# A fused Flamingo block: Gram correction moved between two splits of ctx, last output product by column halves

## The diff under test

On VectorE, the split that makes the low part of ctx of batch 1 is a function of one tile, and the correction of batch 0's Gram matrix and the group deviations stand between its two calls instead of behind both. The last of the 32 output products (tile 1, columns 512 to 1023 of batch 7) is made as two products of 256 columns in two PSUM banks, each with its own addition and its own store.

```diff
--- before.py
+++ after.py
@@ -192,6 +192,10 @@
             t, h = divmod(k, NH)
             return t, slice(h * HALF, (h + 1) * HALF)
 
+        def last_columns(i):
+
+            return slice(D - HALF + i * HALF // 2, D - HALF + (i + 1) * HALF // 2)
+
 
 
         def u_tiles(n):
@@ -336,10 +340,16 @@
                 store(b, 1)
             for k in range(USES):
                 t, cols = use(k)
+                if k == USES - 1:
+                    break
                 sp.wait_ge(out_added, per_use(NB - 1, k))
                 sp.dma_start(out[NB - 1, t][:, cols], uw[(NB - 1) % 2][:, t, cols]).then_inc(stored[t], 16)
+            for i in range(2):
+                sp.wait_ge(out_added, per_use(NB - 1, USES - 1) + i)
+                sp.dma_start(out[NB - 1, T - 1][:, last_columns(i)],
+                             uw[(NB - 1) % 2][:, T - 1, last_columns(i)]).then_inc(stored[T - 1], 16)
             for t in range(T):
-                sp.wait_ge(stored[t], 16 * (NB - 1 + NH))
+                sp.wait_ge(stored[t], 16 * (NB - 1 + NH + t))
 
         @block.gpsimd
         def _(pool):
@@ -914,6 +924,18 @@
                 dve.scalar_tensor_tensor(uw[n % 2][:, t, cols], w_ps[k][:, :], tg2[:, 0:1], uw[n % 2][:, t, cols],
                                          ALU.mult, ALU.add).then_inc(out_added, 1)
 
+            def last_add(i):
+                at = slice(i * HALF // 2, (i + 1) * HALF // 2)
+                dve.wait_ge(out_done, per_use(NB - 1, USES - 1) + i)
+                rows = uw[(NB - 1) % 2][:, T - 1, last_columns(i)]
+                dve.scalar_tensor_tensor(rows, (z_ps[0], w_ps[USES - 1])[i][:, at], tg2[:, 0:1], rows,
+                                         ALU.mult, ALU.add).then_inc(out_added, 1)
+
+            def second_c_low(t):
+                dve.wait_ge(c_hi_s, per_tile(1, t))
+                dve.tensor_tensor(c_lo[:, t, :], c_sb[1][:, t, :], c_hi[:, t, :].bitcast(f32),
+                                  ALU.subtract).then_inc(c_lo_s, 1)
+
             step(dve.memset(group_mean[:, :], 0.0))
             settle()
             for g in range(GPT):
@@ -931,12 +953,10 @@
             dve.tensor_tensor(Wu_lo[:, :, :], Wu_first[:, :, :], Wu_hi[:, :, :].bitcast(f32),
                               ALU.subtract).then_inc(wu_lo_s, 1)
             u_statistics(0)
-            for t in range(T):
-                dve.wait_ge(c_hi_s, per_tile(1, t))
-                dve.tensor_tensor(c_lo[:, t, :], c_sb[1][:, t, :], c_hi[:, t, :].bitcast(f32),
-                                  ALU.subtract).then_inc(c_lo_s, 1)
+            second_c_low(0)
             gram_fix(0)
             group_deviation(0)
+            second_c_low(1)
             dve.wait_ge(router_hi_s, 1)
             dve.tensor_tensor(A_lo[:, :, NN:ZC], t_ps[0][:, :].rearrange("p (k e) -> p k e", k=KD),
                               A_hi[:, :, NN:ZC].bitcast(f32), ALU.subtract).then_inc(router_lo_s, 1)
@@ -1042,8 +1062,10 @@
             gate(1, NB - 1)
             add_out(0, NB - 1)
             zT_low(1, NB - 1)
-            for k in range(1, USES):
+            for k in range(1, USES - 1):
                 add_out(k, NB - 1)
+            for i in range(2):
+                last_add(i)
 
         @block.tensor
         def _(pe):
@@ -1250,6 +1272,18 @@
                     last = pe.matmul(w_ps[k][:, :], zT_lo[:, t, j * P:(j + 1) * P], B_hi[:, j, cols], start=False,
                                      stop=(j == KN - 1))
                 last.then_inc(out_done, 1)
+
+            def last_out():
+
+                for i in range(2):
+                    bank = (z_ps[0], w_ps[USES - 1])[i][:, i * HALF // 2:(i + 1) * HALF // 2]
+                    for j in range(KN):
+                        row = slice(j * P, j * P + P)
+                        for z, w in ((zT_hi, B_hi), (zT_hi, B_lo), (zT_lo, B_hi)):
+                            last = pe.matmul(bank, z[:, T - 1, row], w[:, j, last_columns(i)],
+                                             start=(j == 0 and z is zT_hi and w is B_hi),
+                                             stop=(j == KN - 1 and z is zT_lo))
+                    last.then_inc(out_done, 1)
 
             def keep_busy(times):
 
@@ -1335,7 +1369,7 @@
             out_product(0, last_n)
             out_product(1, last_n, {2: lambda: zT(1, last_n)})
             out_product(2, last_n)
-            out_product(3, last_n)
+            last_out()
 
 
 def kernel(**inputs):
```

## What the kernel has to compute

```python
def attention(inp_q, inp_k, inp_v, Wt, Wp, Wg, Wz, gn_w, gn_b):      # q = layernorm(x), k = v = ctx
    t = jnp.einsum('oc,bcd->bod', Wt, inp_v)
    p = jnp.einsum('oc,bcd->bod', Wp, inp_q)
    g = jnp.einsum('oc,bcd->bod', Wg, inp_k)
    att = jnp.sum(pg * gg, axis=-1, keepdims=True)                   # per group of 32 channels
    y = jnp.einsum('goi,bgid->bgod', Wzg, att * tg)
    yn = (y - mu) * jax.lax.rsqrt(var + 1e-5)                        # mean, var per group
    return yn * gn_w + gn_b + inp_v

def ffn(x, A_w, B_w, Wq_w, keys):                                    # x is a layernorm
    scores = jnp.einsum('bsr,er->bse', jnp.einsum('bsd,rd->bsr', x, Wq_w), keys)
    gate = one_hot(top 16 of 64) * softmax(top 16)
    z = jnp.einsum('bsd,nd->bsn', x, A_w) * gate
    return jnp.einsum('bsn,on->bso', z, B_w) * 2.0

x = x + jnp.tanh(g_xattn[0]) * attention(layernorm(x), ctx, ctx, ...)
x = x + jnp.tanh(g_ffn[0]) * ffn(layernorm(x), ...)
```

## Where the time went without the edit

| what | value |
|---|---|
| median of three runs | 327.59 us |
| profiled execution, its own time | 325.48 us |
| its span in the profile | 323.7 us |
| busy: TensorE, VectorE, ScalarE, GpSimd | 98%, 76%, 54%, 51% |
| TensorE's share of the chain that ended last | 91% |
| granted TensorE clock | 1.0 of full speed |
| GpSimd's additions of x to ctx of batch 0 (L403) | 16.06 to 22.00 us |
| ScalarE's two scaled copies of the Gram matrix (L519) | 23.58 to 24.42 us |
| u product of batch 1 (L1132) | from 26.18 us |
| last output product (L1243, L1250) | 317.62 to 320.36 us |

### One profiled run, no edit

One profiled execution on the slowest core, in us unless ns is written; L12 is line 12 of the kernel. 1 busy time (PEld: TensorE's weight loads), 2 busy tenths in 40 slices (PEclk: granted clock), 3 DMA queues, 4 the chain that ended last, 5 costly groups with the idle time before them and its releaser, 6 DMA issues.

```text
span 323.7 us, 5501 instructions
## 1 busy us (share of the span) xinstructions
PE 317.5 (98%) x1944; PEld 287.3 (89%) x1944; DVE 245.7 (76%) x635; ACT 173.6 (54%) x296; POOL 165.9 (51%) x156
## 2 busy tenths in 40 slices
PE   7999999999999999999999999999999999999995
PEld 6588998899988999898999899898999889989984
DVE  0777897595588836888987798887987798789362
ACT  2579845676256485286536648176555654354110
POOL 0174699199464969239581668429591580010000
PEclk9999999999999999999999999999999999999999
DMA  7999900980640595149951899228962632181102
GB/s 242 410 389 395 373 4 15 335 300 1 206 186 14 183 308 186 59 132 269 398 214 32 274 345 352 69 99 264 365 249 65 226 134 88 44 256 71 65 32 97
DMA packets 27946, 62.68 MB, mean 194 GB/s; under 512 B 2432, under 2 KB 12288, under 8 KB 27920
## 3 DMA queue, kind: packets, MB, share of 16 engines
q1 hardware_dynamic: 27568, 62.14, 54.4%
q10 hardware_dynamic: 352, 0.20, 0.2%
HBM read 46.34 MB, written 15.99 MB: 193 GB/s over the span
## 4 chain that ended last, share of the span: by engine, by line
PE 91%; DMA 4%; DVE 1%; SPq 1%; ACT 1%; issue 1%; ACTq 0%; DVEq 0%
PE z_ps L1213 20%; PE w_ps L1243 18%; PE w_ps L1132 12%; PE w_ps L1213 12%; PE z_ps L1083 9%; PE w_ps L1250 9%; DMA c_sb<-in_ctx 4%; PE t_ps L1160 2%; PE z_ps L1062 2%; PE w_ps L1083 2%; PE t_ps L1190 2%; DVE c_lo L936 1%; PE t_ps L1227 1%; PE z_ps L1160 1%; PE z_ps L1145 1%
## 5 line engine op out<-in xcount | busy, mean ns | idle before, releaser
L1243 PE MATMUL w_ps<-B_hi,zT_hi 128*128 128x512 f32 x128 | 50.8, 397 | 0.0
L1243 PE MATMUL w_ps<-B_lo,zT_hi 128*128 128x512 f32 x128 | 50.0, 391 | 0.0
L369 POOL TENSOR_TENSOR xT_lo<-xT_in,xT_hi 128x512 fp32r<-128x512 f32 x24 | 30.6, 1297 | 20.4 <-ACT xT_hi L481 17.6
L403 POOL TENSOR_TENSOR c_sb<-c_sb,x_sb 128x512 f32<-128x512 f32 x28 | 36.2, 1326 | 7.2 <-ACT c_sb L577 7.2
L388 POOL TENSOR_TENSOR c_lo<-c_sb,c_hi 128x512 fp32r<-128x512 f32 x24 | 30.3, 1293 | 14.3 <-DVE uw L835 14.3
L531 ACT ACTIVATE uw<-w_ps,neg_u 128x512 f32<-128x512 f32 x32 | 20.1, 684 | 28.8 <-DVE neg_u L780 28.8
L1213 PE MATMUL z_ps<-A_hi,hT_hi 128*128 128x288 f32 x160 | 34.6, 298 | 0.2 <-ACT hT_hi L548 0.2
L1250 PE MATMUL w_ps<-B_hi,zT_lo 128*128 128x512 f32 x128 | 34.3, 390 | 0.0
L1213 PE MATMUL z_ps<-A_lo,hT_hi 128*128 128x288 f32 x160 | 34.0, 294 | 0.0
L548 ACT ACTIVATE hT_hi<-t_ps 128x512 fp32r<-128x512 f32 x32 | 18.5, 598 | 28.8 <-DVE t_ps L856 22.4
L369 POOL TENSOR_TENSOR cT_lo<-cT_in,cT_hi 128x512 fp32r<-128x512 f32 x24 | 30.6, 1299 | 2.4 <-DVE uw L835 2.4
(11 more groups left out here) (165 smaller groups left out, 843.0 us busy)
## 6 DMA issues: line engine op xcount, KB each, us to landing
c_sb<-in_ctx SPq DMA_DIRECT2D x16, 512.0 KB, 7.6
x_sb<-in_x SPq DMA_DIRECT2D x16, 512.0 KB, 7.8
xT_in<-in_xT SPq DMA_DIRECT2D x14, 512.0 KB, 6.9
cT_in<-in_cT SPq DMA_DIRECT2D x14, 512.0 KB, 8.0
out_block<-uw SPq DMA_DIRECT2D x14, 512.0 KB, 5.6
w_through<-uw SPq DMA_DIRECT2D x10, 512.0 KB, 3.2
c_sb<-w_through SPq DMA_DIRECT2D x10, 512.0 KB, 4.2
z_through<-zg_sb SPq DMA_DIRECT2D x9, 256.0 KB, 2.3
```

The source lines that it names most:

```text
L369: last = pool.tensor_tensor(lo[:, chunks, :], came[:, chunks, :], hi[:, chunks, :].bitcast(f32), ALU.subtract)
L403: last = pool.tensor_tensor(c_sb[n % 2][:, t, cols], c_sb[n % 2][:, t, cols], x_sb[:, t, cols], ALU.add)
L1243: pe.matmul(w_ps[k][:, :], zT_hi[:, t, row], w[:, j, cols], start=(j == 0 and w is B_hi), stop=False)
```

## Expected

TensorE was taken to bound the kernel, with 91% of the chain that ended last. 0.96 - 0.12 + 0.32 + 0.3 = 1.46 us off 327.59 gave about 326.1 us, range 324.5 to 327.6.

## Timing with the edit

Change in run time: -0.48%.

The changed kernel took 324.51 us (median of 17 runs, 324.24 to 326.65). Seventeen runs of the kernel before, which include the three told above, have a median of 326.0 us. The ratio is 0.9952, 95% interval 0.9935 to 0.9968: half a per cent faster, 1.49 us by the medians. The profiled execution took 324.29 us, with a span of 322.3 us against 323.7 before.

The account below looks back on a forecast made before the run.

Parts of the forecast that it names:

- The head: Start of the kernel: Gram correction ahead of the second c_lo tile lets the n product start at 23.6 us, 0.96 us gained.
- TensorE is nearly gapless from there on, so it should reach the end: After the n product: attention sums and first w tiles move with it, so the 0.96 us reaches the end.
- The length of the splits: VectorE near the start: both c_lo tiles take about 2.27 us each; the second, started near 22.3, ends by 24.6.
- The tail: Last output product, addition and store: 0.12 us lost in the product, 0.32 and 0.3 gained after it, net 0.5.
- The store term: Last store: 128 KB instead of 256 KB, an estimated 0.3 us gained of its 2.0 us to landing.
- The 0.43 us for an addition of 256 columns: Addition left after the last product: about 0.43 us, as in the Gram correction, instead of 0.75; 0.32 gained.
- The way to slower: Tail matmuls at 0.19 us cost 1.8, a later wait swallows the head's gain: about 328.4 us; over 1% slower 0.03.
- The level: Whole kernel: 327.59 us becomes about 326.1, 0.4% faster; chance of staying within 1% 0.89.

## Afterwards

### Why the prediction was right in its sum and wrong in its level

The main cause of the outcome is at the head. TensorE no longer stands still for 0.96 us between the router product and the n product of batch 0. With VectorE's reordering alone, and the tail as before, the kernel took 324.63 us, ratio 0.9955 to the kernel before (0.9933 to 0.9976), while the whole change has 0.9952 (0.9935 to 0.9968). The gap cost twice: its own length, and a low TensorE clock that followed it in most executions. "Full clock" means here an execution with a mean granted clock of 0.998 or more; all others had 0.995 or less.

**The head, "0.96 us gained, bounded by TensorE's router product": right.** The trace after shows the n product directly behind the router product, and at full clock the reordering alone took 324.60 us against 325.53 of the kernel before beside it, 0.93 us less. "TensorE is nearly gapless from there on, so it should reach the end" was right too: no new TensorE wait appeared behind the n product.

**The length of the splits: taken from the row, not explained.** The prediction counted 2.27 us for each split of a ctx tile, at its old place and, as a bound, at its new one. Nearly half of that was waiting. With GpSimd's additions held until both splits were made, and VectorE's order untouched, each split took 1.22 us, both 2.54 instead of 4.51, and the n product's wait went away. So the gap came from the order together with GpSimd at work on the same memory. The Trainium skill, "SBUF — State Buffer", section "Who interferes with whom", states that a VectorE instruction with two SBUF inputs contends with a GpSimd instruction that reads SBUF, and calls the lock on the ports that the two engines share exclusive. The traces agree: 1.22 us for a split with no addition beside it, 2.29 for each of the two among the additions in the kernel before, and 2.26 for one of the additions there instead of 1.27. In the changed kernel the first split still starts among the additions and takes 1.47 us, and one addition 2.26: there GpSimd does most of the waiting. That first split was 0.8 us shorter than the prediction counted, but the router product set the start of the n product either way.

**The tail, "0.5 us net": right in kind, a little too large.** The terms were 0.12 lost in the product, 0.32 gained in the addition and 0.3 in the store. Measured: 0.14 lost (2.88 against 2.74), 0.27 gained in the addition (0.48 against 0.75), 0.15 from the end of the addition to the end of the span (2.49 to 2.34), and 0.06 before the addition; together 0.34. The store term was the mis-sized one, half of what was estimated: half the bytes landed in 1.9 us instead of 2.0. The 0.43 us for an addition of 256 columns was half of 0.87, in which two corrections of 0.48 each overlap. With the last product, its additions and its stores halved alone, and the head as before, the times don't stand clear of the kernel before (0.9996, 0.9967 to 1.0025); at full clock they are 0.21 us lower.

**The way to slower did not come.** The prediction feared matmuls of 0.19 us each at the tail and a later wait that eats the head's gain. The 24 matmuls took 2.88 us, 0.12 each, and no such wait appeared. The 328.4 us given for that case is not what its terms add up to: 327.59 + 1.8 - 0.32 - 0.3 is 328.8.

**The level, "327.59 becomes about 326.1": the step that failed.** The sum of 1.46 us was taken off a median of three runs, 325.56, 327.59 and 328.8, though the profile that every term came from was of an execution of 325.48 us. In 17 runs the kernel before has a median of 326.0, so that the 326.1 forecast for the changed kernel is what the kernel before already took, and the changed kernel came to 324.51. The spread of 3.2 us was seen and only used to widen the range; it was not asked what made it. In 58 further runs of the kernel before, 41 had a mean granted clock of 0.995 or less, and those took 1.2 us more by their medians (326.82 against 325.66). The profiled one, at 1.00, was of the rarer kind, and a sum from its rows speaks of full clock.

**The clock was missing from the sum.** It was put at nothing. The executions with low clock fell from 41 of 58 to 5 of 17 with the change, and in the changed kernel such an execution took 1.45 us more (325.87 against 324.42). That the gap brings the clock down was shown both ways. With eight dummy transposes in the gap and VectorE's order as before, no execution of 12 was below 0.998, and the median fell by 0.9 us (ratio 0.9975, 0.9959 to 0.999) although no work started earlier. With a wait of 0.69 us put back at that place in the changed kernel, 10 of 12 were at 0.995 or less and the whole gain was gone (1.0002, 0.9982 to 1.0023). Two traces with the gap and a mean clock of 0.995 or 0.994 show half clock at it or right behind it, for about 3 us. The Trainium skill, "TensorE: Matmul & The Clock Gate", Part 1, states that the clock is gated to one of two levels by how busy TensorE has been; these two traces agree, with 1.00 before the gap and 0.50 behind it.

So the forecast of 1.46 us and the 1.49 us between the medians agree in part by chance: at full clock the change is worth about 1.2 us (325.66 to 324.42), and the rest comes from fewer executions with low clock. Even the 1.2 is a mean over unlike executions. Of the 17 full-clock executions of the kernel before, twelve took 325.3 to 326.1 us, and five only 324.3 to 324.7, no more than the changed kernel.

Four things stay open. The five quick ones were not traced, so whether their gap was shorter was not seen. The changed kernel still had 5 low executions of 17, and where their clock fell was not traced. In the three kernels in which the correction was moved and TensorE stood still nowhere near it, 10 of 39 executions were low, but with the dummies none of 12: the gap is not the only thing that brings the clock down, unless that difference is chance. And with the tail alone halved, the gap still in place, 5 executions of 12 were low against 41 of 58, which may be chance.

### What to carry to other kernels

Before taking a sum off a median, compare the median with the profiled execution's own time and clock. Where they differ by more than the sum, as here, ask whether the runs have two levels of clock, and whether the change opens or closes a TensorE gap that moves executions between them. Look at what TensorE did ahead of a short gap near the start: here a gap of under 1 us cost about as much again in clock, and eight dummy transposes of 0.13 us each took that part back (0.9 us of the median). Where a VectorE split looks twice as long as its twins, look at what GpSimd runs beside it before moving it.

### What the hardware showed that was not expected

A stop of 0.69 to 0.96 us went with a low mean clock in most executions: 41 of 58 in the kernel before and 10 of 12 with the stop put back into the changed kernel, though only 5 of 12 with the tail halved alone. Two traces of such executions show half clock for about 3 us. The stop stood behind 16 small matmuls (16 x 64 values, 1.92 us). A stop of 0.77 us at 31 us, behind a u product of 512-column matmuls, went with low clock in only 3 of 10 executions, about as often as in kernels with neither stop (10 of 39). What in the work ahead of a stop decides this was not tested.
